# Causal masks with a 64-column one-hot operand, and one maxima bank masked on TensorE

### Which function is being tuned?

```python
def attention_fwd(x, wq, wk, wv, wo, n_heads=32):
    ...
    xq = rotary_pos_emb(xq)
    xk = rotary_pos_emb(xk)
    scale = hd ** (-0.5)
    scores = jnp.einsum('bqhd,bkhd->bhqk', xq, xk) * scale
    causal = jnp.tril(jnp.ones((T, T), dtype=bool))
    scores = jnp.where(causal[None, None], scores, NEG_INF)
    probs = jax.nn.softmax(scores.astype(jnp.float32), axis=-1).astype(xq.dtype)
    out = jnp.einsum('bhqk,bkhd->bqhd', probs, xv).reshape(B, T, C)
    return out @ wo.T
...
x = _layernorm(x + attention_fwd(x, wq, wk, wv, wo))
nx = x * jax.lax.rsqrt(jnp.mean(jnp.square(x), -1, keepdims=True) + RMS_EPS) * ln_w
x = _layernorm(x + (jax.nn.silu(nx @ gate_w.T) * (nx @ up_w.T)) @ down_w.T)
```

### What was edited?

Each causal mask on a score bank was made of a product of 64 columns and one of 128; it is now two products of 64 columns, which write separate halves of the diagonal block. The one-hot matrix is now the operand that moves (64 columns) and the pattern of masked values is the one that is loaded. The products of a unit's parts all come ahead of its masks. The maxima bank of the units (1, 0) and (5, 1), each 256 columns wide with a diagonal block at its end, now gets its masks from two products on TensorE (`hide_keys`, 128 columns each, both units at once), and VectorE takes both maxima in one plain reduction in place of two masked ones. GpSimd writes other constants at the start, and the two units of one other bank swap places.

```diff
@@ -63,12 +63,15 @@
 EVENTS = len(MAX_UNITS)
 
 
-MAX_BESIDE = (((3, 0),), ((1, 0), (5, 1)), ((4, 0),), ((5, 0),), ((0, 0), (6, 1)), ((7, 1),), ((2, 0), (4, 1)),
+MAX_BESIDE = (((3, 0),), ((1, 0), (5, 1)), ((4, 0),), ((5, 0),), ((6, 1), (0, 0)), ((7, 1),), ((2, 0), (4, 1)),
               ((7, 0),), ((6, 0),))
+
+EQUAL_UNITS = ((1, 0), (5, 1))
+TENSOR_MASKED = (EQUAL_UNITS,)
 
 TURN_AT = 4
 FIRST_TURN_AT = 3
-MASKS_MADE = 3 + 1 + 2 * 4
+MASKS_MADE = 3 + 1 + 2 * (2 + 3)
 MAX_BANKS = 4
 
 
@@ -203,9 +206,13 @@
         neg_max = fixed("neg_max", [P, 2, QB])
         m_parts = fixed("m_parts", [P, 32], F32R)
         m_turn = [fixed(f"m_turn{r}", [P, 32]) for r in range(2)]
-        pick = fixed("pick", [P, 2, P], BF16)
+        pick = fixed("pick", [P, 2, HALF_P], BF16)
         later = fixed("later", [P, BLK], BF16)
-        hide_q = fixed("hide_q", [P, HALF_P + P], BF16)
+
+        hide = fixed("hide", [P, 5 * HALF_P], BF16)
+
+        later_keys = (hide[:, HALF_P:3 * HALF_P], hide[:, 0:2 * HALF_P])
+        sooner_queries = (hide[:, 3 * HALF_P:5 * HALF_P], hide[:, 2 * HALF_P:4 * HALF_P])
         SUMS = HEADS * SEQ // P
         sums = recip[0][:, 0:SUMS]
         TOP = 224 * 1024 - 64
@@ -663,7 +670,7 @@
 
             make(nc.gpsimd.memset(pick[:], 0.0))
             make(nc.gpsimd.memset(later[:], 0.0))
-            make(nc.gpsimd.memset(hide_q[:], 0.0))
+            make(nc.gpsimd.memset(hide[:], 0.0))
             pool.wait_ge(small_made, 3)
 
             make(nc.gpsimd.affine_select(
@@ -677,14 +684,17 @@
                 for part in range(2):
                     make(nc.gpsimd.affine_select(
                         out=pick[own, part, :], in_=pick[own, part, :], compare_op=ALU.not_equal, fill=1.0,
-                        base=part * HALF_P, pattern=[[-1, P]], channel_multiplier=1))
+                        base=0, pattern=[[-1, HALF_P]], channel_multiplier=1))
 
                 make(nc.gpsimd.affine_select(
-                    out=hide_q[own, 0:HALF_P], in_=hide_q[own, 0:HALF_P], compare_op=ALU.is_ge, fill=MASKED,
-                    base=0, pattern=[[1, HALF_P]], channel_multiplier=-1))
+                    out=hide[own, HALF_P:2 * HALF_P], in_=hide[own, HALF_P:2 * HALF_P], compare_op=ALU.is_ge,
+                    fill=MASKED, base=0, pattern=[[-1, HALF_P]], channel_multiplier=1))
+                make(nc.gpsimd.memset(hide[own, 2 * HALF_P:3 * HALF_P], MASKED))
+
                 make(nc.gpsimd.affine_select(
-                    out=hide_q[own, HALF_P:], in_=hide_q[own, HALF_P:], compare_op=ALU.is_ge, fill=MASKED,
-                    base=-HALF_P, pattern=[[1, P]], channel_multiplier=-1))
+                    out=hide[own, 3 * HALF_P:4 * HALF_P], in_=hide[own, 3 * HALF_P:4 * HALF_P], compare_op=ALU.is_ge,
+                    fill=MASKED, base=0, pattern=[[1, HALF_P]], channel_multiplier=-1))
+
             def values_of(t, j):
                 at_least(pool, pv_done, (t - 1) * PV_STEP)
                 src = v_sb[:, bass.ds(t, 1), :, :]
@@ -1047,9 +1057,18 @@
                 src = max_ps[(done - taken_by(LEAD_STEPS)) % MAX_BANKS]
                 own = row_max[t % 2]
                 dve.wait_ge(max_scores, done + 1)
-                for k, (qb, c) in enumerate(MAX_BESIDE[n // 2]):
+                units = MAX_BESIDE[n // 2]
+                if units == EQUAL_UNITS and units in TENSOR_MASKED:
+                    places = row_max[t % 2][:].rearrange("p c h q -> p (c h q)")
+                    first, second = (c * 2 * QB + h * QB + qb for qb, c in units)
+                    nc.vector.tensor_reduce(places[:, first:second + 1:second - first],
+                                            src.rearrange("p (k n) -> p k n", k=2), AX.X, ALU.max)\
+                        .then_inc(max_taken, 1)
+                    return
+                for k, (qb, c) in enumerate(units):
                     at, w = max_columns(n // 2, k), max_width(qb, c)
-                    ins = maximum_of(src[:, at:at + w], w, c == qb // 4, own[:, c, h, qb:qb + 1])
+                    ins = maximum_of(src[:, at:at + w], w, c == qb // 4 and units not in TENSOR_MASKED,
+                                     own[:, c, h, qb:qb + 1])
                 ins.then_inc(max_taken, 1)
 
             for tb in range(NBLK - 2):
@@ -1373,17 +1392,31 @@
                     pe.wait_ge(max_taken, taken_by(t) + n + 1 - MAX_BANKS)
                 rows = slice(h * HALF_P, h * HALF_P + DATA)
                 (qb, c), at = MAX_BESIDE[n // 2][k], max_columns(n // 2, k)
-                w = max_width(qb, c)
+                w, masked = max_width(qb, c), MAX_BESIDE[n // 2] in TENSOR_MASKED
                 mm = nc.tensor.matmul(to[:, at:at + w], q_st[s][rows, qb * P:(qb + 1) * P],
-                                      k_st[s][rows, c * BLK:c * BLK + w], start=True, stop=True)
-                if at + w == BLK:
+                                      k_st[s][rows, c * BLK:c * BLK + w], start=k == 0 or not masked, stop=not masked)
+                if at + w == BLK and not masked:
                     mm.then_inc(max_scores, 1)
 
+            def hide_keys(t, n, half):
+
+                h, units = 1 - n % 2, MAX_BESIDE[n // 2]
+                to = max_ps[((t - LEAD_STEPS) * UNITS + n) % MAX_BANKS]
+                rows, end = slice(h * HALF_P, (h + 1) * HALF_P), max_width(*units[0])
+                w, at = BLK - end, BLK - end - P + half * HALF_P
+                both = to.rearrange("p (a n) -> p a n", n=w)[:, end // w - 1:end // w + 1, at:at + HALF_P]
+                mm = nc.tensor.matmul(both, sooner_queries[half][rows, :], pick[rows, :, :],
+                                      start=False, stop=half == 1)
+                if half == 1:
+                    mm.then_inc(max_scores, 1)
+
             def st_scores_of(t, j, own, heads, maxima=False):
 
                 s, unit = j % SLOTS, ST_UNITS[own]
+                cuts = [part for part, (kb, q0, _) in enumerate(unit) if kb == q0]
+                beside = MAX_BESIDE[own] if maxima else ()
                 for part, (kb, q0, blocks) in enumerate(unit):
-                    at, cut, last = at_columns(unit, part), kb == q0, part == len(unit) - 1
+                    at, last = at_columns(unit, part), part == len(unit) - 1
                     to = {h: scores_bank(t, 2 * own + h)[:, at:at + blocks * P] for h in heads}
                     if part == 0:
 
@@ -1393,21 +1426,24 @@
                     for h in heads:
                         rows = slice(h * HALF_P, h * HALF_P + STACK)
                         mm = nc.tensor.matmul(to[h], k_st[s][rows, kb * P:(kb + 1) * P],
-                                              q_st[s][rows, q0 * P:(q0 + blocks) * P], start=True, stop=not cut)
-                        if last and not cut:
+                                              q_st[s][rows, q0 * P:(q0 + blocks) * P],
+                                              start=part == 0, stop=last and not cuts)
+                        if last and not cuts:
                             mm.then_inc(st_scores, 1)
-                    if maxima:
-                        for k in range(part, len(MAX_BESIDE[own]) if last else part + 1):
-                            max_scores_beside(t + 2, 2 * own + heads[0], k)
-                    if cut:
-                        for half, (cols, of) in enumerate(((slice(0, HALF_P), slice(0, HALF_P)),
-                                                           (slice(0, P), slice(HALF_P, HALF_P + P)))):
-                            for h in heads:
-                                rows = slice(h * HALF_P, (h + 1) * HALF_P)
-                                mm = nc.tensor.matmul(to[h][:, cols], pick[rows, half, :], hide_q[rows, of],
-                                                      start=False, stop=half == 1)
-                                if last and half == 1:
-                                    mm.then_inc(st_scores, 1)
+                    for k in range(part, len(beside) if last else min(part + 1, len(beside))):
+                        max_scores_beside(t + 2, 2 * own + heads[0], k)
+                for half in range(2):
+                    for part in cuts:
+                        at = at_columns(unit, part) + half * HALF_P
+                        for h in heads:
+                            rows = slice(h * HALF_P, (h + 1) * HALF_P)
+                            mm = nc.tensor.matmul(scores_bank(t, 2 * own + h)[:, at:at + HALF_P],
+                                                  later_keys[half][rows, :], pick[rows, 0, :],
+                                                  start=False, stop=half == 1)
+                            if half == 1:
+                                mm.then_inc(st_scores, 1)
+                    if beside in TENSOR_MASKED:
+                        hide_keys(t + 2, 2 * own + heads[0], half)
 
             def values(t, j, group):
 
```

### What does the profiler show before the change?

One profiled execution on the slowest core, in us unless ns is written; L12 is line 12 of the kernel. 1 busy time (PEld: TensorE's weight loads), 2 busy tenths in 40 slices (PEclk: granted clock), 3 DMA queues, 4 the chain that ended last, 5 costly groups with the idle time before them and its releaser, 6 DMA issues.

```text
span 1071.8 us, 22628 instructions
## 1 busy us (share of the span) xinstructions
PE 1048.3 (98%) x8224; PEld 782.0 (73%) x8224; DVE 769.9 (72%) x1987; ACT 503.7 (47%) x917; POOL 130.7 (12%) x231
## 2 busy tenths in 40 slices
PE   6999999999999999999999999999999999999996
PEld 5787666666666666666658888878887888878885
DVE  5667779999999999999735656475655756554444
ACT  5131128888888887888664322323132231322220
POOL 2541321000100003013110010000100001000001
PEclk9999999999999999999999999999999999999998
DMA  7776576667644466455142000120001200001001
GB/s 242 256 251 181 164 198 156 151 153 171 158 90 82 84 142 169 98 120 123 22 158 79 20 1 1 60 84 15 1 19 42 88 11 0 1 1 40 0 0 39
DMA packets 60314, 98.24 MB, mean 92 GB/s; under 512 B 9536, under 2 KB 26432, under 8 KB 60224
## 3 DMA queue, kind: packets, MB, share of 16 engines
q1 hardware_dynamic: 60224, 97.02, 33.9%
HBM read 58.46 MB, written 38.01 MB: 90 GB/s over the span
## 4 chain that ended last, share of the span: by engine, by line
PE 94%; DVE 4%; ACT 1%; issue 1%; DMA 1%; SPq 0%; POOLq 0%; POOL 0%; DVEq 0%; ACTq 0%
PE psum L1318 57%; PE psum L1432 15%; PE psum L1395 12%; PE psum L1377 6%; PE psum L1407 3%; PE psum L1361 1%; PE psum L1538 1%; DMA x_raw<-xT 1%; DVE res L1215 1%; DVE x_lo L979 0%; ACT probs L871 0%; DVE psum L1027 0%; DVE stats L1143 0%; DVE res L1305 0%; DVE row_max L1029 0%
## 5 line engine op out<-in xcount | busy, mean ns | idle before, releaser
L871 ACT ACTIVATE probs<-psum 128x512 f32<-128x512 f32 x576 | 302.8, 599 | 66.9 <-PE psum L1407 32.6
L1027 DVE CUSTOM_DVE_ANT_0 psum<-psum,later 128x128 f32<-128x128 f32 (+3 forms) x512 | 234.2, 521 | 16.1 <-PE psum L1361 12.9
L1395 PE MATMUL psum<-q_st,k_st 50*128 50x512 f32 (+3 forms) x768 | 219.8, 386 | 2.1 <-ACT probs L871 1.1
L1377 PE MATMUL psum<-k_st,q_st 48*128 48x512 f32 (+1 forms) x720 | 201.4, 389 | 0.0
L1395 PEld LDWEIGHTS psum<-q_st,k_st 50*128 50x128 f32 x768 | 124.4, 186 | 76.1 <-ACT probs L871 71.1
L1432 PE MATMUL psum<-probs,v_pair 128*32 128x256 f32 (+1 forms) x2816 | 177.8, 347 | 0.4 <-DVE row_max L1029 0.4
L1198 DVE TENSOR_TENSOR hid<-psum,hid 128x512 f32<-128x512 f32 x56 | 38.6, 690 | 152.7 <-PE psum L1318 152.5
L1029 DVE TENSOR_REDUCE row_max<-psum 128x1 f32<-128x512 f32 x240 | 147.5, 674 | 0.0
L929 ACT ACTIVATE hid<-psum 128x512 f32<-128x512 f32 x56 | 33.5, 598 | 208.0 <-PE psum L1318 190.1
L1407 PE MATMUL psum<-hide_q,pick 64*128 64x64 bf16 (+1 forms) x1024 | 121.1, 209 | 0.0
L1377 PEld LDWEIGHTS psum<-k_st,q_st 48*128 48x128 f32 x720 | 110.6, 186 | 1.3 <-DVE row_max L1027 1.2
(11 more groups left out here) (122 smaller groups left out, 1635.2 us busy)
## 6 DMA issues: line engine op xcount, KB each, us to landing
qk_parts<-rot_hi SPq DMA_DIRECT2D x32, 512.0 KB, 5.2
q_st<-qk_parts SPq DMA_DIRECT2D x64, 192.0 KB, 5.2
k_st<-qk_parts SPq DMA_DIRECT2D x64, 192.0 KB, 5.8
qk_parts<-rot_lo SPq DMA_DIRECT2D x16, 512.0 KB, 5.9
attn_raw<-o_sb SPq DMA_DIRECT2D x64, 128.0 KB, 2.5
q_st<-m_turn SPq DMA_DIRECT2D x256, 2.0 KB
res<-x SPq DMA_DIRECT2D x4, 1024.0 KB, 6.2
recip<-sum_recip SPq DMA_DIRECT2D x16, 256.0 KB
```

What stands on the lines that cost most here:

```text
L871: nc.scalar.activation(probs[:, n, :], scores_bank(t, n) if isinstance(t, int) else st_ps[n % ST_RING], ACT.Exp, scale=SCALE)\
L1027: return nc.vector.tensor_tensor_reduce(src, src, later[:, BLK - w:], 1.0, 2 * MASKED, ALU.add, ALU.max, to)
L1377: mm = nc.tensor.matmul(to[:, at:at + w], q_st[s][rows, qb * P:(qb + 1) * P], k_st[s][rows, c * BLK:c * BLK + w], start=True, stop=True)
L1395: mm = nc.tensor.matmul(to[h], k_st[s][rows, kb * P:(kb + 1) * P], q_st[s][rows, q0 * P:(q0 + blocks) * P], start=True, stop=not cut)
```

### What were the times without the change?

| | before |
|---|---|
| median of three timed runs | 1075.28 us (1074.57 to 1075.89) |
| the profiled execution: time, span | 1073.6 us, 1071.8 us |
| TensorE granted clock, mean | 0.997 |
| busy, share of the span: PE, PE weight load | 98%, 73% |
| busy, share of the span: VectorE, ScalarE, GpSimd | 72%, 47%, 12% |
| chain that ended last, by engine | PE 94%, VectorE 4% |
| chain by line: L1318 (split products), L1432, L1395, L1377, L1407 | 57%, 15%, 12%, 6%, 3% |

### What was predicted before the run?

TensorE and VectorE were both taken as full in attention, with TensorE's smaller saving setting the gain: up to 10 us from narrower masks less 5 us for new products, leaving 3 to 5 us. Forecast 1071.0 us, range 1065.5 to 1076.5.

### Faster or slower?

About level: a run takes 0.44% less time than it did.

The changed kernel takes 1070.65 us (median of six runs, 1069.04 to 1071.20) against 1074.57 us before (six runs, 1073.70 to 1075.89): a ratio of 0.9956, with a 95% interval of 0.9944 to 0.9967. That is 3.9 us by the medians and 4.7 us by the ratio. It lies in attention. From the first score load to the last, attention takes 400.0 us in the profiled execution before (156.0 to 556.0) and 396.2 us in the one after (157.3 to 553.5).

The account below looks back on a forecast made before the run.

Parts of the forecast that it names:

- TensorE and VectorE are both full, a gain needs both, and the smaller saving (TensorE's) counts: Attention, 290 to 390 us: TensorE 100.00 us and VectorE 99.54 us of work, so both must shorten and the smaller saving counts.
- VectorE saves 0.32 us a step: Row maxima in attention: one plain reduction (0.61 us) replaces two masked ones (0.77), saving 9.6 us in 30 steps.
- The 120 new products cost some 83 ns a pair, 5 us in all: Masks of the maxima bank on TensorE: 120 added products of 128 columns, 0.17 us a step.
- A third fewer mask columns saves a third of the masks' share of the chain, 10 us: Score masks on TensorE: they hold 8.2% of a 12.15 us step, 1.0 us, so 0.33 us a step is saved.
- The sum, 3 to 5 us: TensorE in attention: what is left of the narrower masks' saving after the new products' cost, 3 to 5 us.
- The constants at the start and the swapped units cost nothing: GpSimd's constants at the start and the two swapped units were claimed to cost nothing on the path.
- The other side: Masks cost issue and weight load, not columns: nothing saved, 120 products add 7 us, 1082 us; chance of slower 0.14.

### Why the prediction came out right, and what was wrong inside it

The forecast was 1071.0 us (1065.5 to 1076.5), faster; measured were 1070.65 us against 1074.57 us before. Attention runs in steps of two heads each, 30 of them with row maxima. The main cause of the gain: in all but four of these steps TensorE sets the pace, and it needs less time for a score bank with its mask, partly since the second mask product is narrower and partly since in a bank of two score products both now come ahead of the masks. With the width alone put back the kernel took 1076.02 us, with the order alone put back 1076.24 us; either one undoes the whole gain. In the other four steps, in which VectorE also takes a reciprocal, VectorE set the pace, and its lighter load shortens them from 12.45 to 12.11 us, 1.3 us in all. Moving the mask of the maxima bank from VectorE to TensorE still brings nothing on balance: with only the score masks changed, and the maxima bank masked by VectorE as before, the kernel took 1070.36 us.

- **TensorE and VectorE are both full, a gain needs both, and the smaller saving (TensorE's) counts.** This step failed. With VectorE's work as it was and only the score masks changed, the whole gain was there (1070.36 us). VectorE's 99.54% was no limit: full, it takes 12.02 us for a step with its old work, and a step took 12.17 us before, so there were 0.15 us to gain on TensorE alone, 3.9 us in 26 steps, and 4.2 us were measured. Beyond that the two limits do lie close together: at 12.02 us VectorE was 100.00% busy and TensorE waited for it. That TensorE's saving sets the gain held for all but the four steps.
- **VectorE saves 0.32 us a step.** The size held: where VectorE sets the pace, in the steps with a reciprocal, a step takes 12.44 to 12.46 us with two masked instructions, with TensorE's work as before, as changed or without the new products, and 12.12 us with one plain one and no new products, some 0.33 us less. But it pays in four steps and not in 30: taking it out of the changed kernel costs 1.3 us. It is worth 4.4 us only where the new products are also absent (1070.36 to 1066.01 us).
- **The 120 new products cost some 83 ns a pair, 5 us in all.** This held: without them, and VectorE just as light, the kernel took 1066.01 instead of 1070.65 us, 4.6 us or 77 ns a pair; in the steps that TensorE paces it is 0.17 us, or some 85 ns a pair. So the move pays 4.6 us on TensorE to take 4.4 us of waiting for VectorE away.
- **A third fewer mask columns saves a third of the masks' share of the chain, 10 us.** This step failed. The width is worth 5.4 us. 512 products lost 64 columns each, by estimate 28 ns (products of 512 columns in the feed-forward start 227 ns apart), 14.5 us in all; 10.5 ns each show. That the rest is hidden by the other head's half of the array is likely and was not tried. The prediction said that side-by-side work makes the term smaller, and did not put a number on it.
- **The order of the products had no term in the sum.** This was as large an omission: it is worth 5.6 us, as much as the width. It is seen only in those stretches between values products that hold banks of two score products, which grew by 0.03 to 0.08 us when the old order was put back.
- **The sum, 3 to 5 us (what the narrower masks save, less what the new products cost), came out right by luck, because these errors cancel.** Measured from the kernel before: 4.6 us for the new products, 5.6 us back from the order, 1.3 us back in the four steps that VectorE paced, and some 1.6 us for the remainder (width in the old order, swapped operands), 3.9 us in all; the remainder is a difference and was not run. The 5.4 us of the width were measured in the new order, so they do not add to the 5.6 us of the order.
- **The constants at the start and the swapped units cost nothing.** Nothing speaks against it: the first score load comes at 156.0 us before and between 155.0 and 157.6 us in the changed kernel and its five variants. The swapped units were not run apart.
- **The other side was that a mask costs its load, not its columns, giving 1082 us.** This did not happen: at equal loads the kernel was 5.4 us slower with the second mask product 128 columns wide. Its 7 us also took some 60 ns for each new product, where the sum had about 62 ns for a pair.

On the loads the Trainium skill, page "TensorE: Matmul & The Clock Gate", section "LDWEIGHTS (loading the stationary operand)", says that a load takes as long as its columns demand, whatever the contraction depth; its section "Weight-path perf modes — Fast Weight Load (FWL) and DoubleRow" adds that 128 columns of a type other than FP32 load about twice as fast. The trace agrees: a load of 128 columns takes 185 ns for the scores with 50 rows in float32 and 188 ns for the feed-forward with 128 rows, and 95 ns for the masks with 64 rows in bfloat16.

### What carries over to other kernels?

A busy share near 100% is not yet a limit: here VectorE at 99.54% still left 0.15 us of a 12.17 us step to be gained on TensorE alone. Look for the steps in which one engine waits for the other, and price both sides of a move from them; the move here cost TensorE as much as it took off the waiting for VectorE. In a chain of short TensorE products that alternates with another kind, it is worth trying to put the slow-loading products ahead and the quick ones last; here that order was worth 5.6 us, and the rows suggest that only what stands at the end of a group is exposed. Cut a step into the groups between two switches of TensorE and compare their lengths: shares of the chain stayed at 8.2% for the masks, while the groups showed the gain and the cost apart. Then look at single steps as well, since a mean can hide a few long ones: here four of 30 steps held all of VectorE's part in the gain.

### What did the hardware show unexpectedly?

After a run of values products the next score load is nearly always late by the same amount, and the trace names ScalarE as the releaser:

```profile
313.36 0.18 PEld L1428 LDWEIGHTS psum<-q_st,k_st 50*128 50x128 f32 x1 [0.41 <-ACT probs L881]
```

Between 200 and 500 us the gap is 0.41 us behind five of the six runs of a step and 0.20 us behind the longest, in all seven kernels, and the values groups take 5.13 to 5.14 us a step in all of them, however the exponentials were timed; so it does not behave like a wait for ScalarE. The values products use 128 rows and 32 columns of the array, the scores a half of the rows (48 or 50 of 64) and 128 columns. The Trainium skill, page "TensorEngine Tiling (Array Packing)", section "Key Properties", says that changing the tiling mode drains the engine. The fixed gap fits that; no run here took the change of mode away.

With only the score masks changed, VectorE's masked maxima of 512 columns read 767 ns on average instead of 702 in the changed kernel, and its read-outs 201 instead of 139, while the masked maxima of 256 columns still start 0.38 us apart as before. The length of a record grew and the cost did not. So a full VectorE in the profile need not be the limit. In that kernel and in the changed one with VectorE's two masked instructions put back, VectorE does the same work and is 100.00% busy, yet a step without a reciprocal takes 12.02 us in one, where TensorE waits for VectorE, and 12.09 us in the other, which is TensorE's own time in the changed kernel; the steps in which VectorE also takes a reciprocal last 12.46 and 12.44 us.
